# Holding the high channels' tiles as two halves of a chunk's time in two groups of 64 rows

**Profile.** How to read it: one execution, slowest core, us unless ns; L and a number is a source line. 1 busy time by engine, 2 the same in 40 slices (tenths; PEclk the granted TensorE clock), 3 DMA queues, 4 the chain that set the end, 5 groups by cost and what they waited for, 6 DMA issues and landing times.

```text
span 2735.4 us, 29678 instructions
## 1 busy us (share of the span) xinstructions
PE 2285.4 (84%) x7670; PEld 771.5 (28%) x7670; DVE 2639.1 (96%) x2496; ACT 2466.9 (90%) x3964; POOL 2615.1 (96%) x654
## 2 busy tenths in 40 slices
PE   6777778888888888888888888888888888888878
PEld 3222222233222222222222322222223222222323
DVE  6999999999999999999999999999999999999986
ACT  5777777999999999999999999999999999999966
POOL 4999999999999999999999999999999999999991
PEclk8888888999999999999999999999999999999979
DMA  6454554555655655556556556556555555455442
GB/s 226 168 169 154 182 170 158 191 185 172 202 189 179 203 181 190 192 181 195 187 181 202 181 189 201 179 191 198 174 195 192 176 193 196 160 194 191 161 127 72
DMA packets 160903, 494.03 MB, mean 181 GB/s; under 512 B 20992, under 2 KB 26240, under 8 KB 143904
## 3 DMA queue, kind: packets, MB, share of 16 engines
q1 hardware_dynamic: 160736, 492.13, 54.4%
HBM read 400.16 MB, written 91.88 MB: 180 GB/s over the span
## 4 chain that ended last, share of the span: by engine, by line
POOL 51%; issue 27%; DVE 13%; ACT 5%; PE 3%; DMA 1%; POOLq 0%; ACTq 0%; SPq 0%; DVEq 0%
POOL R L578 32%; POOL D L572 15%; DVE R L1069 9%; POOL du L565 4%; DVE D L1053 2%; PE G L1302 1%; ACT DA L742 1%; PE G L1269 1%; ACT dl L720 1%; DVE yv L1085 1%; ACT sq L748 0%; PE Y L1326 0%; ACT u L699 0%; POOL R L604 0%; DVE xq L1095 0%
## 5 line engine op out<-in xcount | busy, mean ns | idle before, releaser
L1069 DVE TENSOR_TENSOR_SCAN R<-DA,R,D 128x512 f32<-128x512 f32 x1344 | 1639.9, 1259 | 27.0 <-ACT DA L742 24.9
L578 POOL TENSOR_TENSOR R<-R,Cs 128x2048 f32<-128x2048 f32 x384 | 1596.9, 4186 | 1.0 <-DVE R L1069 1.0
L742 ACT ACTIVATE DA<-ds,kept_w 128x512 f32<-128x512 f32 x1536 | 1048.0, 687 | 156.1 <-DVE R L1069 143.8
L572 POOL TENSOR_TENSOR D<-us,Bs 128x2048 f32<-128x2048 f32 x193 | 878.1, 4550 | 23.8 <-DVE R L1069 14.4
L1302 PE MATMUL G<-un,wcv 96*128 96x512 f32 x1024 | 551.3, 677 | 21.8 <-ACT rs L753 11.5
L1326 PE MATMUL Y<-R,kept_w 128*32 128x512 f32 x3072 | 416.6, 618 | 114.5 <-POOL R L578 114.0
L1053 DVE TENSOR_TENSOR D<-us,PB 128x2048 f32<-128x2048 f32 x191 | 430.4, 2254 | 7.6 <-DMA us<-lo_d 7.4
L1302 PEld LDWEIGHTS G<-un,wcv 96*128 96x128 f32 x1024 | 206.4, 212 | 354.9 <-issue 283.5
L1069 DVE TENSOR_TENSOR_SCAN R<-DA,D 128x512 f32<-128x512 f32 x192 | 222.2, 1201 | 7.3 <-ACT DA L742 6.7
L1269 PE MATMUL G<-sq,kept_w 96*96 96x512 f32 x256 | 155.9, 694 | 80.4 <-DVE dl L1076 42.3
L1269 PE MATMUL G<-st,kept_w 128*128 128x512 f32 x256 | 144.3, 655 | 69.4 <-ACT st L713 69.4
(11 more groups left out here) (202 smaller groups left out, 2910.3 us busy)
## 6 DMA issues: line engine op xcount, KB each, us to landing
Bs<-bc_d SPq DMA_DIRECT2D x128, 512.0 KB, 4.5
us<-lo_d SPq DMA_DIRECT2D x64, 1024.0 KB, 7.2
ds<-lo_d SPq DMA_DIRECT2D x64, 1024.0 KB, 6.9
Cs<-bc_d SPq DMA_DIRECT2D x128, 512.0 KB, 4.8
us<-hi_d SPq DMA_DIRECT2D x64, 512.0 KB, 6.0
ds<-hi_d SPq DMA_DIRECT2D x64, 512.0 KB, 5.2
lo_d<-dl SPq DMA_DIRECT2D x64, 256.0 KB, 2.0
lo_d<-du SPq DMA_DIRECT2D x64, 256.0 KB, 2.0
```

Of the source, the lines that this page charges most:

```text
L572: nc.gpsimd.tensor_tensor(shaped(D[:, s % NDBU, :, :], s), low(us, s) if s in LOWS else high(us), of_states(Bs, s), ALU.mult).then_inc(don ...
L578: nc.gpsimd.tensor_tensor(shaped(R[:, s, :, 0:T], s), shaped(R[:, s, :, 1:S], s), of_states(Cs, s), ALU.mult).then_inc(hc_done.sem, 1)
L742: nc.scalar.activation(DA[j % NDA][:, :], ds[:, i, :], ACT.Exp, scale=A[:, j:j + 1]).then_inc(exp_done.sem, 1)
L1069: nc.vector.tensor_tensor_scan(R[:, s, q, 1:S], DA[j % NDA][:, :], D[:, s % NDBU, q, :], before, ALU.mult, ALU.add).then_inc(scanned.sem, 1)
```

**Starting point.**

- median of 3 runs: 2733.51 us (2731.73 to 2736.5)
- the profiled execution: 2737.15 us, its span 2735.4 us
- granted TensorE clock, mean: 0.941
- PE busy: 2285.4 us (84%), 7670 matmul instructions
- DVE busy: 2639.1 us (96%)
- ACT busy: 2466.9 us (90%)
- POOL busy: 2615.1 us (96%)
- chain that ended last: POOL 51%, issue 27%, DVE 13%, ACT 5%, PE 3%
- DMA: 494.03 MB, mean 181 GB/s

**Reference program.**

```python
x = x + mamba(group_norm(x))           # in it:
    xm, z  = split(u @ in_proj_w.T)               # 192 channels each
    xm     = silu(causal_conv4(xm) + conv_b)
    dt, Bm, Cm = split(xm @ x_proj_w.T)           # 6, 16, 16
    delta  = softplus(dt @ dt_proj_w.T + dt_proj_b)
    h      = exp(delta * A) * h + delta * xm * Bm    # for each token, 192 x 16 values
    y      = sum_n(h * Cm) + xm * D
    out    = layer_norm((y * silu(z)) @ out_proj_w.T)
t = tokens(x)
t = t + attention(layer_norm(t));  t = t + ffn_fp8(layer_norm(t))
```

**Change tried.** The high channels' block becomes 128 rows by 256 columns: rows 0 to 63 hold the 64 channels at the first 256 tokens of the chunk, rows 64 to 127 the same channels at the last 256. The tiles raw, u, z, dl, du and yv are 768 columns wide where they were 1024. The elementwise instructions on ACT, DVE and POOL that covered the high block work on 256 columns in place of 512, those that covered both blocks on 768 in place of 1024. On TensorE each matmul for the high channels becomes two of 256 columns: for the convolution, z and delta projections each writes 64 rows; for the skip each also reads 64 rows; x_proj and out_proj read all 128 rows, with weights that are zero in the other 64. The sum over states of quads 4 and 5 has 8 matmuls of 256 columns in place of 4 of 512. The write of the high rows of delta and of delta * u to DRAM is two transfers of 64 rows x 1 KB in place of one of 64 rows x 2 KB, and the reads behind them wait for three writes in place of two. The scan's own tiles (D, ds, us, R, the decays) are as before.

```diff
+H = T // 2
+W2 = T + H
...
-        wom = sb("wom", [LOW, 2])
+        wom = sb("wom", [LOW, 3])
...
-        raw = sb("raw", [LOW, 4, T])
-        u = sb("u", [LOW, 2, 2, T])
-        z = sb("z", [LOW, ZS, 2, T])
+        raw = sb("raw", [LOW, 2, W2])
+        u = sb("u", [LOW, 2, W2])
+        z = sb("z", [LOW, ZS, W2])
...
-        dl = sb("dl", [LOW, 2, T])
-        du = sb("du", [LOW, 2, T])
+        dl = sb("dl", [LOW, W2])
+        du = sb("du", [LOW, W2])
...
-        yv = sb("yv", [LOW, 2, T])
+        yv = sb("yv", [LOW, W2])
...
+        def part(v):
+            return slice(0, T) if v == 0 else slice(T, W2)
+        def halves():
+            return [(slice(HIGH * h, HIGH * h + HIGH), slice(H * h, H * h + H)) for h in range(2)]
...
+            def spill_high(p, w, src):
+                for rows, cs in halves():
+                    sp_eng.dma_start(hi_d[p, w].rearrange("e i t -> (e i) t")[:, cs], src[rows, part(1)])\
+                        .then_inc(sp_out[w], 16)
             def spill(k, w):
...
-                sp_eng.dma_start(lo_d[p, w].rearrange("e i t -> (e i) t"), src[:, 0, :]).then_inc(sp_out[w], 16)
-                sp_eng.dma_start(hi_d[p, w].rearrange("e i t -> (e i) t"), src[0:HIGH, 1, :]).then_inc(sp_out[w], 16)
+                sp_eng.dma_start(lo_d[p, w].rearrange("e i t -> (e i) t"), src[:, part(0)]).then_inc(sp_out[w], 16)
+                spill_high(p, w, src)
...
             def spread(k, w, n, dst, landed):
...
-                sp_eng.wait_ge(sp_out[w], count(k, 32, 32))
+                sp_eng.wait_ge(sp_out[w], count(k, 48, 48))
...
             def delta_u(k):
...
-                    pool.wait_ge(sp_out[1], count(k - 1, 32, 32))
-                nc.gpsimd.tensor_tensor(du[:, :, :], dl[:, :, :], u[:, place(k) % 2, :, :], ALU.mult)\
+                    pool.wait_ge(sp_out[1], count(k - 1, 48, 48))
+                nc.gpsimd.tensor_tensor(du[:, :], dl[:, :], u[:, place(k) % 2, :], ALU.mult)\
...
             def evac(k, n, src, after):
...
-                    nc.scalar.activation(raw[:, v, :], src[:, :], ACT.Identity,
+                    nc.scalar.activation(raw[:, 0, part(v)], src[:, 0:T - H * v], ACT.Identity,
...
-                    nc.scalar.copy(raw[:, n + 1, :], src[:, :]).then_inc(front_ev.sem, 1)
+                    v = n - 1
+                    nc.scalar.copy(raw[:, 1, part(v)], src[:, 0:T - H * v]).then_inc(front_ev.sem, 1)
             def silu_u(k, after=None):
...
-                nc.scalar.activation(u[:, place(k) % 2, :, :], raw[:, 0:2, :], ACT.Silu).then_inc(silued.sem, 1)
+                nc.scalar.activation(u[:, place(k) % 2, :], raw[:, 0, :], ACT.Silu).then_inc(silued.sem, 1)
             def silu(k):
...
-                nc.scalar.activation(z[:, k % ZS, :, :], raw[:, 2:4, :], ACT.Silu).then_inc(silued.sem, 1)
+                nc.scalar.activation(z[:, k % ZS, :], raw[:, 1, :], ACT.Silu).then_inc(silued.sem, 1)
...
             def parts(k, v, src):
...
-                    act.wait_ge(sp_out[0], count(k - 1, 32, 32))
-                nc.scalar.activation(dl[:, v, :], src[:, :], ACT.Exp).then_inc(sp_done.sem, 1)
+                    act.wait_ge(sp_out[0], count(k - 1, 48, 48))
+                nc.scalar.activation(dl[:, part(v)], src[:, 0:T - H * v], ACT.Exp).then_inc(sp_done.sem, 1)
             def softplus(k):
...
-                nc.scalar.activation(dl[:, :, :], dl[:, :, :], ACT.Ln, bias=1.0).then_inc(sp_done.sem, 1)
+                nc.scalar.activation(dl[:, :], dl[:, :], ACT.Ln, bias=1.0).then_inc(sp_done.sem, 1)
             def beginning():
...
-                    nc.scalar.copy(z[:, 0, v, :], DA[v][:, :]).then_inc(front_ev.sem, 1)
+                    nc.scalar.copy(z[:, 0, part(v)], DA[v][:, 0:T - H * v]).then_inc(front_ev.sem, 1)
...
-                nc.scalar.activation(z[:, 0, :, :], z[:, 0, :, :], ACT.Silu).then_inc(silued.sem, 1)
+                nc.scalar.activation(z[:, 0, :], z[:, 0, :], ACT.Silu).then_inc(silued.sem, 1)
...
-            for v in range(2):
+            for v in range(3):
...
             def delta(k, *src):
...
-                    last = nc.vector.scalar_tensor_tensor(out=dl[:, v, :], in0=dl[:, v, :], scalar=LINEAR,
-                                                          in1=src[v][:, :], op0=ALU.min, op1=ALU.max)
+                    last = nc.vector.scalar_tensor_tensor(out=dl[:, part(v)], in0=dl[:, part(v)],
+                                                          scalar=LINEAR, in1=src[v][:, 0:T - H * v], op0=ALU.min, op1=ALU.max)
...
             def gate(k, v):
...
-                nc.vector.tensor_tensor(yv[:, v, :], Y[:, :], z[:, k % ZS, v, :], ALU.mult).then_inc(gated.sem, 1)
+                nc.vector.tensor_tensor(yv[:, part(v)], Y[:, 0:T - H * v], z[:, k % ZS, part(v)], ALU.mult).then_inc(gated.sem, 1)
             def conv(k, v, o, taps=range(TAPS)):
...
-                    last = mm(o[:, :], wcv[:, t, v * LOW:(v + 1) * LOW], un[:, t:t + T], start=(t == 0),
-                              stop=(t == TAPS - 1))
+                    if v == 0:
+                        last = mm(o[:, :], wcv[:, t, 0:LOW], un[:, t:t + T], start=(t == 0), stop=(t == TAPS - 1))
+                        continue
+                    for rows, cs in halves():
+                        last = mm(o[rows, 0:H], wcv[:, t, LOW:LOW + HIGH], un[:, t + cs.start:t + cs.stop],
+                                  start=(t == 0), stop=(t == TAPS - 1))
...
             def z_proj(k, v, o):
-                one(o[:, :], wz[:, v * LOW:(v + 1) * LOW], un[:, HALO:]).then_inc(front_mm.sem, 1)
+                if v == 0:
+                    last = one(o[:, :], wz[:, 0:LOW], un[:, HALO:])
+                else:
+                    for rows, cs in halves():
+                        last = one(o[rows, 0:H], wz[:, LOW:LOW + HIGH], un[:, HALO + cs.start:HALO + cs.stop])
+                last.then_inc(front_mm.sem, 1)
             def x_proj(k, o):
...
-                mm(o[:, :], wx[:, 0, :], u[:, place(k) % 2, 0, :], start=True, stop=False)
-                mm(o[:, :], wx[:, 1, :], u[:, place(k) % 2, 1, :], start=False, stop=True).then_inc(back_mm.sem, 1)
+                mm(o[:, :], wx[:, 0, :], u[:, place(k) % 2, part(0)], start=True, stop=False)
+                for _, cs in halves():
+                    last = mm(o[:, cs], wx[:, 1 + cs.start // H, :], u[:, place(k) % 2, part(1)], start=False,
+                              stop=cs.start > 0)
+                last.then_inc(back_mm.sem, 1)
             def dt_proj(k, v, o):
...
-                one(o[:, :], dtw[:, v * LOW:(v + 1) * LOW], st[:, :]).then_inc(back_mm.sem, 1)
+                if v == 0:
+                    last = one(o[:, :], dtw[:, 0:LOW], st[:, :])
+                else:
+                    for rows, cs in halves():
+                        last = one(o[rows, 0:H], dtw[:, LOW:LOW + HIGH], st[:, cs])
+                last.then_inc(back_mm.sem, 1)
             def sum_states(k, s):
...
-                    last = mm(Y[32 * q:32 * q + 32, :], sumsel, R[:, s, q, 0:T],
-                              start=s == 0, stop=s in (3, 5))
+                    if s in LOWS:
+                        last = mm(Y[32 * q:32 * q + 32, :], sumsel, R[:, s, q, 0:T], start=s == 0, stop=s == 3)
+                        continue
+                    for rows, cs in halves():
+                        at = rows.start + 32 * (q % 2)
+                        last = mm(Y[at:at + 32, 0:H], sumsel, R[:, s, q, cs], start=False, stop=s == 5 and q > 1)
...
             def add_skip(k, v):
...
-                last = mm(Y[:, :], wd[:, v, :], u[:, place(k) % 2, v, :], start=v == 1, stop=False)
-                if v:
-                    last.then_inc(skipped.sem, 1)
+                if v == 0:
+                    mm(Y[:, :], wd[:, 0, :], u[:, place(k) % 2, part(0)], start=False, stop=False)
+                    return
+                for rows, cs in halves():
+                    last = mm(Y[rows, 0:H], wd[rows, 1, rows], u[rows, place(k) % 2, part(1)], start=True, stop=False)
+                last.then_inc(skipped.sem, 1)
             def out_proj(k, o):
...
-                mm(o[0:C, :], wo[:, 0, :], yv[:, 0, :], start=True, stop=False)
-                mm(o[0:C, :], wo[:, 1, :], yv[:, 1, :], start=False, stop=True).then_inc(post_mm.sem, 1)
+                mm(o[0:C, :], wo[:, 0, :], yv[:, part(0)], start=True, stop=False)
+                for _, cs in halves():
+                    last = mm(o[0:C, cs], wo[:, 1 + cs.start // H, :], yv[:, part(1)], start=False,
+                              stop=cs.start > 0)
+                last.then_inc(post_mm.sem, 1)
...
-                     (chan[LOW:, None] == ychan[None, LOW:]) & once[LOW:, None] & once[None, LOW:]], 1)
+                     (chan[LOW:, None] == ychan[None, LOW:])], 1)
...
-    wx = np.zeros((LOW, 2, 128), np.float32)
+    wx = np.zeros((LOW, 3, 128), np.float32)
...
+    wx[HIGH:, 2] = wx[:HIGH, 1]
...
+    wo = np.zeros((LOW, 3, C), np.float32)
```

(6 more changed lines are left out.)

**Outcome.** Faster: a run takes 1.8% less time than it did.

| | before | after |
|---|---|---|
| median of 3 runs | 2733.51 us | 2687.51 us (2686.11 to 2687.96) |
| ratio to before, 95% interval | | 0.9823 (0.9806 to 0.9839) |
| profiled execution, span | 2735.4 us | 2686.2 us |
| POOL busy | 2615.1 us | 2580.1 us |
| DVE busy | 2639.1 us | 2601.5 us |

The kernel is 46.0 us faster. 34 us of gain were forecast, that is 2699 us with a range of 2684 to 2718; the measured time lies in its lower part. The two spans, each of one profiled execution, are 49.2 us apart, for the one profiled before the change (2737.15 us) was longer than the three that the median is taken from.

What follows compares the result with a forecast made beforehand. The prediction took DVE and POOL, both full in the steady part, as the bound; the smaller loss, DVE's 34 us over 64 chunks, gave 2733.5 - 34 = 2699 us, range 2684 to 2718 in 8 cases of 10.

Steps and rivals of the forecast that it cites:

- both full: Steady part: DVE busy 329.36 and POOL 329.50 of 331 us, so time falls only by what both lose a chunk.
- 0.59 us a chunk for POOL: POOL's delta * u at 2377 ns loses a quarter: 0.59 us a chunk, 38 us in all.
- 0.54 for DVE: DVE loses half of one gate and half of one delta step: 0.54 us a chunk, 34 us in all.
- The rule that the smaller loss sets the pace: Of POOL's 38 us and DVE's 34 us over 64 chunks, the smaller, 34 us, is the gain.
- ACT's relief: ACT's six pieces lose 256 columns each, at most 1.6 us a chunk; not the limit, but should hold up scans less.
- TensorE's possible relief: TensorE streams no more columns; matmuls with 64 output rows may overlap as those with 32 do, relieving PE; no size given.
- TensorE as the way to a loss: Rival: 34 more matmuls a chunk without overlap, PE gains 3.7 us a chunk, about 2745 us; slower by over 0.2%: chance 0.06.
- The writes to DRAM in shorter pieces: Extra DRAM writes cost issue slots of a queue with slack; spread reads are needed much later than they land.

**Why the prediction was right, and which term it lacked.**

**The pace is POOL's, and its shorter product is the main cause.** The prediction said that POOL and DVE were both full (329.50 and 329.36 us busy of 331), and that a chunk gets shorter by what both lose. With POOL's product delta * u alone put back to 1024 columns the kernel took 2719.5 us, 32.0 of the 46.0 us. The forecast of this term was 34 us: 0.59 us a chunk for POOL and 0.54 for DVE, the smaller taken. Measured were 0.55 us for POOL (2377 to 1828 ns) and 0.54 for DVE (2656 to 2121 ns in its four instructions), and the median period, the time between two starts of that product, fell by 0.58 us. POOL's 0.59 was a quarter of 2377 ns, as if the instruction had no fixed part.

**DVE had to follow, but does not add.** With DVE's two steps alone put back the kernel took 2711.0 us, so without DVE's shorter steps half of the gain, 23.5 us, would be lost; with both POOL's and DVE's put back it took 2720.2 us, as with POOL's alone. Two full engines in lockstep give max(), not a sum. The rule that the smaller loss sets the pace was hardly put to a test by the change itself, in which both engines lost the same within 0.02 us. Where one of them loses nothing the rule gives no gain at all, but 22.5 us were gained with DVE left long, and 14.0 us with POOL left long. The idle time that each still had before the change, from 1176 to 2500 us, is of that size: DVE 10.7 us in 1324 and POOL 7.2, which over the whole span makes an estimated 22 and 15 us. "Both full" left these terms out. With the whole change POOL's idle time fell from 1.5 to 0.1 us in 331, and from 514 to 2500 us POOL waited for scans for 0.2 us in all.

**ACT was priced at nothing, and so was TensorE; together they are the term that was lacking.** The prediction called ACT's relief (at most 1.6 us a chunk; its busy time fell by 74.7 us, 1.2 us a chunk) no limit, and left TensorE's possible relief without a price. Each of the two alone is worth little: with ACT's long pieces put back alone 2.4 us came back. Beside POOL's and DVE's long steps the kernel took 2720.2 us (0.9951 of before); with ACT's long pieces too, 0.9958; with TensorE's program of before instead, 0.9956; with both, 0.9999 (0.999 to 1.0008). The step from either of the mixed ones to the last is 0.41 to 0.43%, 11 to 12 us, a quarter of the gain: it is lost only when both are long again, while each of them alone costs 0.05 to 0.07%, within the intervals. A part of it is the first front, the work ahead of the first chunk's product: that product starts at 27.9 us instead of 30.8, and with POOL's and DVE's work put back at 28.1, with TensorE's too at 30.1, with all four at 31.0.

**Slow chunks are where the rest of it shows, and they come with TensorE's heavier program and its low clock.** The kernel before had 24 periods of 41 to 42 us among those of 40.6, the one after had 7 over 0.3 us above its 40.1, and the excess over the median, summed, fell from 16.0 to 7.6 us. In one slow chunk of the kernel before ACT stood 1.41 us before a copy until a matmul chain was done, the decay behind it was late, and DVE and POOL lost 0.99 and 0.36 us. That chain of three matmuls took 1.49 us at a granted clock of 0.51 (1.2 GHz), where after the change it took 0.81 us at 1.00 (2.4 GHz). From 500 us on, 12 of the 21 chunks that held a stretch at 1.2 GHz were slow before the change, and none of 32 after it. With TensorE's program put back beside POOL's and DVE's work there were 17 slow periods even with the short ACT, and 18 with the long one, against 5 and 3 with TensorE's lighter program. So their number goes with TensorE's program and not with ACT's; ACT's length shows in the excess (10.1 and 14.2 us) and in the time. That a low clock under the heavier program makes the matmuls late, and that an ACT without spare time then passes more of the delay on, is read from the traces, one of each kernel, and not tested; that 11 to 12 us need both engines is shown by the times.

**TensorE as the way to a loss.** The rival was that 34 more short matmuls a chunk would load TensorE by 3.7 us, giving 2745 us. There are 34 more a chunk (9846 - 7670 over 64), but its busy time fell from 2285.4 to 2187.1 us. The prediction left open whether matmuls with 64 output rows overlap. They do, in part: 0.165 us of busy time for 256 columns of the convolution with 64 output rows, against 0.257 us for 256 with 128 rows. The Trainium skill, "TensorEngine Tiling (Array Packing)", section "Theoretical Speedup", puts the gain at up to 2x where a dimension is at most 64; this case's trace agrees with the bound: 0.257 / 0.165 = 1.6x here.

**The writes to DRAM in shorter pieces** were said to cost nothing. With all four engines' work put back and only the transfers left changed the kernel took 2735.8 us beside 2735.9: nothing that shows, as forecast.

**What to carry to other kernels.**

Where two engines are full in lockstep, price a change by the time between two starts of one instruction of a chunk in the trace, and take the engine that has no idle time left; where only one of the two was cut (beside ACT and TensorE) the gain was 22.5 us (DVE left long) or 14.0 us (POOL left long) of 46.0. Look at the distribution of these periods and not at their mean: slow ones among equal ones tell of a delay that is passed on now and then. Ask of each where it starts and what the granted clock was there: here they came with the heavier program of TensorE, an engine that was not full on average. And put back engines in pairs as well as singly: to put back ACT's or TensorE's work beside that of the full engines cost 1 to 4 us each, and to put back both cost 13 to 16. Rows that hold a copy of other rows are paid on each elementwise engine; two halves of time in their place cost twice as many matmuls, but these overlap.

**What the runs showed of the hardware.**

Extra matmuls did not make TensorE busier. With two more products a chunk (a z and a delta projection whose results are overwritten) its busy time from 1176 to 2500 us was 1091.95 us and the mean granted clock 0.97, without them 1089.66 us at 0.94. For an experiment it means that TensorE's load has to be read from its busy time and not from the number of matmuls that were added.

The granted clock went with TensorE's own program. Such a mean mixes the two levels, 1.2 and 2.4 GHz. It was 0.907 to 0.922 over the span in every execution of the kernels with the lighter program, whichever work of POOL, DVE and ACT was put back, 0.932 to 0.940 with the two extra products, and 0.936 to 0.949 with TensorE's program of before. No run isolates which of its matmuls, or which of its pauses, made the clock fall. What the low level costs one chain is in the rows: 1.49 us for three matmuls at 0.51, 0.81 us at 1.00. On the chunks it is seen mostly where TensorE's program was heavy: of those from 500 us on with a stretch at 1.2 GHz 29 of 75 were slow in the three kernels with the old program, 3 of 110 in the kernel after and in two more with the lighter one, and 5 of 37 with DVE's steps alone put back. So the kernel with the lower mean clock (0.918 for 0.941) is the faster one.
